# The last six 1 MB stores of a pairwise-interaction kernel, each split into 120 partitions and two times 4 partitions

## The edit

The stores of the last three groups, two each, are issued as three transfers instead of one: partitions 0 to 119 (30 runs of four rows), then partitions 120 to 123, then partitions 124 to 127. The small ones count on a semaphore of their own, for which SyncE waits at the end. The bytes, their places and the number of bytes stored stay the same; the first 122 stores are as before.

```diff
+    FIFTEENTHS = 3
...
+        rest_stored = sem("rest_stored")
...
-                    rows = inter_out[n * GROUP + h * BLOCK:n * GROUP + (h + 1) * BLOCK, :]
-                    sp.dma_start(rows.rearrange("b (q f) -> q b f", q=RUNS),
-                                 inter[:, n % LOOP, h, :]).then_inc(stored[n % LOOP], DMA)
+                    rows = inter_out[n * GROUP + h * BLOCK:n * GROUP + (h + 1) * BLOCK, :].rearrange(
+                        "b (q f) -> q b f", q=RUNS)
+                    if n < GROUPS - FIFTEENTHS:
+                        sp.dma_start(rows, inter[:, n % LOOP, h, :]).then_inc(stored[n % LOOP], DMA)
+                    else:
+
+                        sp.dma_start(rows[0:30], inter[0:30 * BLOCK, n % LOOP, h, :]).then_inc(stored[n % LOOP], DMA)
+                        for q in (30, 31):
+                            sp.dma_start(rows[q, :, :], inter[q * BLOCK:(q + 1) * BLOCK, n % LOOP, h, :]
+                                         ).then_inc(rest_stored, DMA)
+            sp.wait_ge(rest_stored, 2 * TILES * FIFTEENTHS * DMA)
```

## The computation

```python
# x: (512, 256), w: (256,), v: (256, 16)
linear = w * x
vv = v @ v.T
inter = jnp.einsum('bi,bj,ij->bij', x, x, vv)
B = x.shape[0]
return jnp.concatenate([linear, inter.reshape(B, -1)], axis=1)
```

## The kernel as it stood

| | us |
|---|---|
| median of 3 runs (lowest to highest) | 352.27 (350.92 to 352.95) |
| the profiled execution | 354.48 |
| its span | 351.5 |
| PE busy | 293.6 |
| DVE busy | 224.0 |
| ACT busy | 178.4 |

### Its profile

The page is one execution under the profiler, slowest core; times in us unless marked ns, Lnnn a source line. Parts: engine busy times, 40 slices in busy tenths (PEclk is TensorE's granted clock), DMA queues, the critical chain, the costliest instruction groups (busy, mean ns, idle before and its releaser), DMA issues.

```text
span 351.5 us, 6389 instructions
## 1 busy us (share of the span) xinstructions
PE 293.6 (84%) x2178; PEld 221.4 (63%) x2178; DVE 224.0 (64%) x342; ACT 178.4 (51%) x321; POOL 11.6 (3%) x10
## 2 busy tenths in 40 slices
PE   3999999999999999999998899889888889860000
PEld 2677777777777777777776666667666666640000
DVE  5488877777777777777765765675575676540000
ACT  1366666666666666666655555554564565550000
POOL 4800000000000000000000000000000000000000
PEclk9999999999999999999999999999999999995555
DMA  3099999999999999999999999999999999999960
GB/s 80 16 359 422 418 423 415 420 420 420 421 420 421 420 418 419 422 419 420 418 419 419 420 419 420 418 419 420 418 421 420 413 420 414 420 423 421 421 272 23
DMA packets 19571, 135.59 MB, mean 386 GB/s; under 512 B 2376, under 2 KB 3048, under 8 KB 3176
## 3 DMA queue, kind: packets, MB, share of 16 engines
q1 hardware_dynamic: 19232, 134.77, 92.8%
q0 software_dynamic: 144, 0.52, 0.8%
q10 hardware_dynamic: 184, 0.16, 0.2%
HBM read 0.70 MB, written 134.74 MB: 385 GB/s over the span
## 4 chain that ended last, share of the span: by engine, by line
DMA 47%; PE 39%; DVE 2%; issue 1%; ACT 1%; DVEq 0%; ACTq 0%
DMA out_dram<-inter 47%; PE bank L166 33%; PE bank L154 5%; DVE fixed L271 1%; ACT inter L217 1%; DVE fixed L250 1%; DMA v_sb<-in_L_rec_v_dram 1%; DVE inter L285 0%; PE bank L191 0%; DVE moving L270 0%; DVE moving L248 0%; DVE v_wide L242 0%; DVEq L283 0%; ACTq L215 0%; DVEq L264 0%
## 5 line engine op out<-in xcount | busy, mean ns | idle before, releaser
L166 PE MATMUL bank<-moving,fixed 64*128 64x256 f32 x2048 | 256.9, 392 | 17.0 <-DVE fixed L271 14.4
L217 ACT ACTIVATE inter<-bank 128x512 f32<-128x512 f32 x320 | 177.2, 596 | 133.6 <-PE bank L166 86.2
L166 PEld LDWEIGHTS bank<-moving,fixed 64*128 64x128 f32 x2048 | 201.9, 189 | 67.6 <-issue 44.4
L285 DVE COPY inter<-bank 128x512 f32<-128x512 f32 x192 | 129.2, 686 | 84.5 <-DMA out_dram<-inter 49.3
L271 DVE TENSOR_TENSOR fixed<-bank,vT_blocks 128x1024 f32<-128x1024 f32 x63 | 76.4, 1213 | 0.0
L154 PE MATMUL bank<-x_sb,pick 32*128 (+1 forms) x126 | 44.2, 430 | 0.0
L154 PEld LDWEIGHTS bank<-x_sb,pick 32*128 32x128 f32 x126 | 18.6, 184 | 21.2 <-issue 21.2
L270 DVE TENSOR_TENSOR moving<-bank,vT 128x256 f32<-128x256 f32 x63 | 26.5, 420 | 1.8 <-PE bank L154 0.5
L129 POOL TENSOR_TENSOR linear<-x_sb,w_sb 32x4096 f32<-32x4096 f32 x1 | 8.8, 8823 | 4.0 <-DMA w_sb<-in_L_rec_w_dram 4.0
L191 PE MATMUL bank<-ident,v_wide 128*128 128x128 f32 x4 | 1.2, 462 | 3.0 <-DVE v_wide L242 3.0
L191 PEld LDWEIGHTS bank<-ident,v_wide 128*128 128x128 f32 x4 | 0.9, 323 | 3.0 <-DVE v_wide L242 3.0
(11 more groups left out here) (8 smaller groups left out, 1.4 us busy)
## 6 DMA issues: line engine op xcount, KB each, us to landing
out_dram<-inter SPq DMA_DIRECT2D x128, 1024.0 KB, 21.5
x_sb<-in_r_x_dram SPq DMA_DIRECT2D x1, 512.0 KB, 5.0
out_dram<-linear POOLq DMA_DIRECT2D x1, 512.0 KB, 5.2
x_wide<-in_r_x_dram ACTq DMA_DIRECT2D x1, 128.0 KB
w_sb<-in_L_rec_w_dram ACTq DMA_DIRECT2D x1, 32.0 KB, 4.4
v_sb<-in_L_rec_v_dram SPq DMA_DIRECT2D x1, 16.0 KB, 1.8
```

Of the source, the lines that this page charges most:

```text
L166: mm = pe.matmul(bank_at(i, pos)[:, t, :], fixed[i % 2][rows, 2 * two + t, :, :].rearrange("p q c -> p (q c)"), moving[i % 2][rows, :], st ...
L217: act.activation(inter[:, i, h, two * 2 * F:(two + 1) * 2 * F], bank_at(i, place(o))[:, :, :].rearrange("p t f -> p (t f)"), ACT.Copy).the ...
L285: dve.tensor_copy(inter[:, i, h, two * 2 * F:(two + 1) * 2 * F], bank_at(i, place(o))[:, :, :].rearrange("p t f -> p (t f)")).then_inc(dve ...
```

## Expected

The prediction took one late DMA engine, draining stores alone, to bound the end. Skipping it would move the end from 350.8 to 343.3 us, saving 7.5 us; less 0.3 us, 352.3 - 7.2 = 345.1 us, range 343.3 to 352.3.

## Measured

Run time went up by 3.4%.

The changed kernel takes 364.5 us (median of 4 runs, 363.8 to 364.8) where the kernel before took 352.61 us (4 runs of it): a ratio of 1.0337, 95% interval 1.03 to 1.0374. It is slower.

What follows compares the result with a forecast made beforehand.

Steps and rivals of the forecast that it cites:

- the engine left out was taken to be the late one: Last six stores: the sixteenth engine, skipped by 120-partition stores, assumed to be the late one, ending near 336 us; saving 7.5 us.
- The cut over fifteen engines: Last six blocks: 120 = 15 x 8 partitions, read as eight pieces each for fifteen engines, the sixteenth skipped.
- the single late engine that ends alone: End of the store drain: one engine working alone for about 11 us, 340 to about 350.7 us, at 25 to 33 GB/s.
- the 15.0 us that it was to be spared: Last six stores: the skipped engine loses 6 x 2.50 = 15.0 us of work.
- its weak step: End of the drain: rows don't say which engine is late; if one of the eleven unchanged ones, nothing changes (352 us).
- a chance of 0.30 to no gain or a loss: Whole kernel: chances 0.17 same and 0.13 slower, against 0.70 faster.
- a worse spread of the 120 partitions: Last six stores: the 120 partitions spread worse over the engines; would eat only part of the 7.5 us saving.
- untidier splitting: Last six blocks: 0.3 us taken back from the 7.5 us saving.
- All pieces were priced at 0.31 us: Stores at 420 GB/s: a 1 MB store takes 2.50 us, each engine moving eight 8 KB pieces of 0.31 us.
- The slower end that it named: End of the drain: late engine among the four taking small stores, ending 3.7 us later, at 356.0 us; slower chance 0.13.
- The late engine's own backlog sets the end: End of the drain: one engine is late, not slow at the end, and everything else waits for it.
- the additional issues stayed hidden: Store queue: twelve more stores issued while the queue is still full up to 327.8 us, so their issue should be hidden.

## Looking back

### Why the prediction was wrong

The prediction said 345.1 us (343.3 to 352.3), faster by 7.2 us; the change made the kernel slower, 364.5 us against 352.6 us.

- **The main cause: the 120-partition stores slow each other's pieces and those of older stores still in flight.** With these stores in flight the rate fell from 420 to 330 GB/s at a DMA share of 0.96. One of the sixteen DMA engines is late, that is, it works alone at the end of both kernels; with four ordinary stores still in its queue, it took 23.5 us for them where it had taken 9.8 us. These 13.7 us, less the 2.4 us that it was ahead in that execution, make up the rise of the span from 351.5 to 362.9 us. Without the 4-partition stores the kernel still took 365.4 us, so those aren't it. With fifteen engines again and no 4-partition stores, but partitions 32 to 91 read in two stores of 60, it took 352.05 us, so the number of engines isn't it either. Two stores of 64 partitions from 0 to 63 and 64 to 127 cost 1.3% (357.2 us), the same two from 32 to 95 nothing (352.7 us): for these it is shown that the partitions read make the difference. For the 120-partition store that is argued from them, as the stores of 60 changed the cut along with the partitions.
- **The step that failed first: the engine left out was taken to be the late one.** The cut over fifteen engines was read rightly (one update of the semaphore at issue, then fifteen landings), and so was the single late engine that ends alone. But the late engine was among the fifteen: it did its share of all six new stores in 2.45 us each, so the 15.0 us that it was to be spared were 0. The prediction named this as its weak step and left a chance of 0.30 to no gain or a loss; the 352.05 us of the fifteen engines that read partitions 32 to 91, as long as the kernel before, show the saving to be nothing. This step alone would have left the time near 352 us, inside the range. The Trainium skill, page "DMA: Bandwidth & Descriptors", section "Why a DMA increments its semaphore by 16 and not by 1", says that such a store takes the largest number up to 16 that divides both outer sizes, and the lowest-numbered engines. The trace agrees on the number (fifteen landings for 120 partitions, four for 4); it has no engine numbers.
- **The term that was mis-sized: a worse spread of the 120 partitions.** It was put down as something that "would eat only part of the saving", and 0.3 us was set aside for untidier splitting. It cost 13.7 us on the late engine, and this took the time beyond the range. All pieces were priced at 0.31 us, as if a piece's time depended on its size alone; between 325 and 335 us the 8 KB pieces took 0.374 us on average, and 53 of them over 0.5 us, where in the kernel before they took 0.313 us and none over 0.5.
- **The slower end that it named didn't come about.** It was to be 356.0 us, with the late engine taking small stores as well. The small stores' last landing was at 347.4 us, 15 us ahead of the late engine's, so they were on other engines.
- **What held.** The late engine's own backlog sets the end: giving it 7.5 us more, by cutting the last three stores over eight engines of which it is one, raised the time by 7.0 us, to 359.8 us. And the additional issues stayed hidden: the last ended at 338.9 us, later than the 327.8 us that was reckoned with, but still 24 us ahead of the end.

Which partitions get in each other's way isn't settled by these runs. The Trainium skill, page "SBUF — State Buffer", section "Door 1: The DMA port swizzle", has each partition below 32 share a port with the one 32 above it, and likewise from 64 on; 32 to 95 then reach all sixteen ports, 0 to 63 eight. The direction agrees: 32 to 95 was free (419 GB/s), the halves apart were not. The size doesn't. The Trainium skill gives, in the same section, 196 GB/s for one transfer of 1 MiB on partitions 0 to 63 alone. Queued stores from 0 to 63 and 64 to 127 in turn ran at 301 GB/s for 5 us and then at 406. That the engines get out of step, and so read different halves, would explain this; it wasn't tried. Nor is reading from few partitions slow by itself: eight engines that all read partitions 0 to 31 had no piece over 0.5 us from 320 us on.

### What to carry to other kernels

A store cut into a number of partitions other than the usual one can change two things besides the share of each engine: the partitions that are read at the same moment, and so the time of a piece in the stores still in flight (0.374 us here for 0.313); the price of a piece has to be measured in the new cut. Before work is moved off a late engine, find out whether the new cut leaves that one out: a few stores cut over eight or four engines, and their landings, narrow it down. Here a DMA share near 1 with a fallen rate (0.96 and 330 GB/s) meant slower pieces, not missing work.

### What the runs showed of the hardware

One DMA engine of the sixteen falls behind steadily, though all have the same pieces: in the kernel before its landings go from 161.59 us (group 26) to 265.49 us (group 46), 5.20 us for a group, where the median landing goes from 154.54 to 254.47, 5.00 us. From 273 to 314 us a store takes it 2.53 to 2.59 us, and from 314 us on 2.42 to 2.48 us, although the other DMA engines go on until about 340 us: the step comes when the compute engines end, at 314.4 us. In the changed kernel they end at 311.9 us, and the same step (2.59, then 2.48 us) comes at 311.9 us. Whether the compute slows this engine, or something else that ends with it, is open.
